# Moving the gathers of a LoRA kernel from SyncE's DMA queue to ScalarE's

### What does this kernel compute?

```python
B_sel = B[adapter_ids]; A_sel = A[adapter_ids]
Bx  = einsum('bni,bri->bnr', x, B_sel)
t   = einsum('bnr,bor->bno', Bx, A_sel)            # input of the layer below
base   = einsum('bsi,oi->bso', t, W_org)
q      = einsum('bi,ki->bk', t.mean(axis=1), Wq)
coeffs = softmax(einsum('bk,ek->be', q, lora_keys) / sqrt(K))
h      = einsum('bsi,eir->bser', t, lora_down)
delta  = einsum('be,bser,ero->bso', coeffs, h, lora_up)
y = x + base + delta
```

### Which lines change?

ScalarE, not SyncE, reads the ids and issues the eight gathers of A and then eight gathers of B, before its first copy. B gets a buffer and a semaphore for each row instead of four of each in rotation. SyncE begins with the six chunks of the weight ring, the constants and x 0, without a wait; the rest of its order stays.

```diff
-        b_sb = [sb(f"b_sb{i}", [P, C * R], F32) for i in range(SLOTS)]
+        b_sb = [sb(f"b_sb{i}", [P, C * R], F32) for i in range(NB)]
-        b_in = [sem(f"b_in{i}") for i in range(SLOTS)]
+        b_in = [sem(f"b_in{i}") for i in range(NB)]
...
-            load_w(0)
-            _, adapter = nc.values_load_multi_w_load_instructions(
-                ids[0:1, 0:NB], engines=[mybir.EngineType.SP], min_val=0, max_val=NA - 1)
-            for b in range(NB):
-                sp.dma_start(a_raw[:, b, :, :].rearrange("p c r -> p (c r)"),
-                             of_adapter(a_tab, b)).then_inc(a_in, 16)
-            for n in range(1, WRING):
+            for n in range(WRING):
                 load_w(n)
-            for b in range(SLOTS):
-                load_b(b)
             sp.dma_start(consts_sb[:, :], consts).then_inc(const_in, 16)
             sp.dma_start(selm_sb[:, :, :, :], sel_m).then_inc(const_in, 16)
+            for k in range(XP):
+                load_x(0, k)
             for n in range(WRING, C):
                 load_w(n)
-            for k in range(XP):
-                load_x(0, k)
             sp.dma_start(up_sb[:, :, :], up).then_inc(up_in, 16)
...
                 if n >= LAG and b < NB:
-                    if k == 0:
-                        load_b(b)
                     load_x(b, k)
...
-                    pe.wait_ge(b_in[b % SLOTS], (b // SLOTS + 1) * 16)
+                    pe.wait_ge(b_in[b], 16)
...
+            _, adapter = nc.values_load_multi_w_load_instructions(
+                ids[0:1, 0:NB], engines=[mybir.EngineType.Activation], min_val=0, max_val=NA - 1)
...
+            for b in range(NB):
+                act.dma_start(a_raw[:, b, :, :].rearrange("p c r -> p (c r)"),
+                              of_adapter(a_tab, b)).then_inc(a_in, 16)
+            for b in range(NB):
+                act.dma_start(b_sb[b][:, :], of_adapter(b_tab, b)).then_inc(b_in[b], 16)
             quarters(0)
```

More of the change, by code:

```diff
@@ L181, in load_w @@
                 sp.dma_start(w_ring[:, n % WRING, :], w_cat[n, :, :]).then_inc(w_in[n % WRING], 16)
[L183 to L190, removed]
             def load_x(b, k):
@@ L250, in bx @@
                     at = c % 4 * TILE
-                    mm = nc.tensor.matmul(bx_ps[at:at + R, :], b_sb[b % SLOTS][:, c * R:(c + 1) * R],
+                    mm = nc.tensor.matmul(bx_ps[at:at + R, :], b_sb[b][:, c * R:(c + 1) * R],
                                           chunks(b, c), start=(c < 4), stop=(c >= C - 4))
@@ L422, in copy_p, with of_adapter @@
                                    p_ps[j][TILE * g:TILE * (g + 1), :]).then_inc(pw_act, 1)
+            _, adapter = nc.values_load_multi_w_load_instructions(
+                ids[0:1, 0:NB], engines=[mybir.EngineType.Activation], min_val=0, max_val=NA - 1)
+            def of_adapter(table, b):
+                return table[bass.ds(adapter[b], 1), :, :, :].rearrange("a p c r -> (a p) (c r)")
+            for b in range(NB):
[3 more added lines that the diff above has]
+                act.dma_start(b_sb[b][:, :], of_adapter(b_tab, b)).then_inc(b_in[b], 16)
             quarters(0)
```

### What did one profiled run look like?

The page is one execution under the profiler, slowest core; times in us unless marked ns, Lnnn a source line. Parts: engine busy times, 40 slices in busy tenths (PEclk is TensorE's granted clock), DMA queues, the critical chain, the costliest instruction groups (busy, mean ns, idle before and its releaser), DMA issues.

```text
span 265.7 us, 2884 instructions
## 1 busy us (share of the span) xinstructions
PE 224.0 (84%) x967; PEld 70.0 (26%) x980; DVE 127.1 (48%) x243; ACT 53.0 (20%) x105; POOL 0.2 (0%) x4
## 2 busy tenths in 40 slices
PE   0089999999999949889989899899899884996970
PEld 0034444444444422211221211212222210321110
DVE  1020000000000068335888767888958971789692
ACT  1000000000000081531331422513413410423100
POOL 0000000000000000000000000000000000000000
PEclk9999999999999986968999979999799998898575
DMA  5699999998999999950699999999999999995698
GB/s 207 179 372 429 401 429 424 422 369 325 422 465 416 403 416 429 416 244 38 255 375 401 416 419 414 355 358 371 300 406 326 380 342 421 430 380 236 276 414 355
DMA packets 14265, 95.89 MB, mean 361 GB/s; under 512 B 1584, under 2 KB 3888, under 8 KB 3888
## 3 DMA queue, kind: packets, MB, share of 16 engines
q1 hardware_dynamic: 14256, 95.76, 91.1%
HBM read 62.20 MB, written 33.55 MB: 360 GB/s over the span
## 4 chain that ended last, share of the span: by engine, by line
PE 73%; DMA 8%; DVE 5%; ACT 5%; SPq 3%; issue 2%; DVEq 0%; ACTq 0%
PE y_ps L317 22%; PE m_ps L276 13%; PE bx_ps L251 11%; PE y_ps L301 9%; PE m_row_ps L290 8%; PE m_row_ps L318 5%; DMA out_y<-xs 4%; DVE xs L505 4%; DMA xs<-in_x 3%; PE x_row_ps L261 3%; SPq L202 2%; ACT m_rows L415 2%; PE m_ps L319 1%; ACT x_quarters L385 1%; SPq L205 1%
## 5 line engine op out<-in xcount | busy, mean ns | idle before, releaser
L505 DVE TENSOR_TENSOR xs<-y_ps,xs 128x512 f32 (+1 forms) x128 | 84.0, 686 | 27.6 <-PE y_ps L301 24.7
L317 PE MATMUL y_ps<-xs,a_ord 128*128 128x512 f32 x128 | 60.2, 615 | 14.2 <-DVE a_ord L516 14.2
L301 PE MATMUL y_ps<-x_rows,m_rows 128*128 128x512 bf16 x115 | 44.7, 434 | 2.4 <-DVE xs L505 2.0
L276 PE MATMUL m_ps<-up_sb,g_scaled 128*32 128x512 f32 x256 | 40.1, 714 | 3.5 <-DVE g_scaled L481 2.7
L251 PE MATMUL bx_ps<-xs,b_sb 128*16 128x512 f32 x256 | 33.3, 611 | 5.6 <-DMA xs<-in_x 4.8
L519 DVE COPY wat_sb<-m_ps 128x128 f32<-128x128 f32 x1 | 0.3, 292 | 77.8 <-PE m_ps L319 77.8
L317 PEld LDWEIGHTS y_ps<-xs,a_ord 128*128 128x128 f32 x128 | 24.1, 198 | 39.5 <-issue 39.5
L290 PE MATMUL m_row_ps<-m_part,selm_sb 32*128 32x512 bf16 x96 | 28.4, 404 | 6.4 <-ACT m_rows L415 3.7
L301 PEld LDWEIGHTS y_ps<-x_rows,m_rows 128*128 128x128 bf16 x128 | 11.3, 99 | 69.8 <-issue 34.6
L385 ACT COPY x_quarters<-bx_ps 128x512 f32<-128x512 f32 x8 | 4.7, 585 | 106.2 <-PE bx_ps L251 106.2
L415 ACT CAST m_rows<-m_row_ps 128x512 f32 (+1 forms) x32 | 18.7, 584 | 29.4 <-PE m_row_ps L290 29.4
(11 more groups left out here) (36 smaller groups left out, 79.3 us busy)
## 6 DMA issues: line engine op xcount, KB each, us to landing
xs<-in_x SPq DMA_DIRECT2D x32, 1024.0 KB, 9.5
out_y<-xs SPq DMA_DIRECT2D x32, 1024.0 KB, 9.4
xs<-in_w_cat SPq DMA_DIRECT2D x16, 1344.0 KB, 10.6
up_sb<-in_up SPq DMA_DIRECT2D x1, 4096.0 KB, 23.8
xs<-in_a_tab SPq DMA_DIRECT2D x8, 128.0 KB, 2.1
b_sb<-in_b_tab SPq DMA_DIRECT2D x8, 128.0 KB, 14.1
selm_sb<-in_sel_m SPq DMA_DIRECT2D x1, 192.0 KB, 16.2
consts_sb<-in_consts SPq DMA_DIRECT2D x1, 133.0 KB, 15.5
```

What stands on the lines that cost most here:

```text
L276: mm = nc.tensor.matmul(m_ps[TILE * j:TILE * (j + 1), :], g_scaled[:, k, :], up_sb[:, k, j * S:(j + 1) * S], start=(k == 0), stop=(k == KE ...
L301: nc.tensor.matmul(y_ps[c % NY][:, :], m_rows[:, b % 2, c * P:(c + 1) * P], x_rows_of(b), start=True, stop=True).then_inc(y_mm, 1)
L317: nc.tensor.matmul(p_ps[j][:, :], a_ord[:, c, :], w[:, j * S:(j + 1) * S], **on)
L505: nc.vector.tensor_tensor(chunks(b, c), y_ps[c % NY][:, :], chunks(b, c), ALU.add).then_inc(y_added, 1)
```

### How long did it take before?

| | before |
|---|---|
| median of 3 runs | 269.26 us |
| lowest and highest | 265.26 and 271.03 us |
| span of the profiled execution, not one of the three | 265.7 us |
| TensorE, VectorE, ScalarE busy | 84%, 48%, 20% of the span |
| DMA moved | 95.89 MB, mean 361 GB/s |

### What did the forecast say?

Until the weights are used up, the prediction took TensorE to bound the kernel, and A's landing to bound TensorE. It summed 269.3 + 9 (late A) - 1.3 (loop) = 277 us, between 266 and 287.

### What happened to the run time?

Run time went up by 6.9%.

| | before | after |
|---|---|---|
| median | 270.14 us (4 runs) | 287.37 us (4 runs) |
| lowest | 265.26 us | 282.23 us |
| ratio to before, 95% interval | | 1.069 [1.061, 1.076] |
| first matmul of the prologue | 14.23 us | 33.49 us |
| prologue ends (first matmul of `add_quarters`) | 92.89 us | 112.08 us |

The change makes the kernel 6.9% slower, which is 18 us of 265 (16 to 20 by the interval). Every kernel here has some executions that are a few per cent longer, which the ratio leaves out; the profile after is of one of these (span 289.8 us), so only its prologue is read here, and not the length of its loop.

What follows compares the result with a forecast made beforehand.

Steps and rivals of the forecast that it cites:

- TensorE starts with A's landing: Prologue: matmuls begin at 14.23 us after A's last gather lands at 13.63; any shift moves the whole prologue and the loop.
- share by bytes: Prologue, gathers of A beside bulk loads: if queues share by bytes, A's 1.05 MB needs 5 us and nothing is lost.
- by rows: Prologue: if A's 1 KB rows take turns with 10.5 KB weight rows, A lands near 24 us, about 10 us late.
- 9 us lost to the bulk loads beside the gathers: Prologue: the loss taken for A landing late beside six weight chunks and x 0, 9 us added to the time.
- add some more: Prologue: x 0 could delay A's landing beyond the about 10 us of the ring; no size given.
- 1.3 us less in the loop: Loop: four gathers of B, 0.5 MB, are removed, saving 1.3 us at 409 GB/s.
- 0.4 us from an earlier read of the ids: Start of the kernel: SyncE's first weight issue no longer precedes the ids, which removes 0.4 us.
- The strongest rival: Prologue: gathers get through beside the bulk as quickly as today; only 0.4 and 1.3 us stay, 267.5 us; no separate chance.

### Why was the prediction right in its direction and wrong in its size?

The main cause: the eight gathers of A, moved to ScalarE's queue, had to take turns row by row with the bulk loads that SyncE now issues at once. From 12 to 33 us the two queues moved 1147 and 1148 rows, with 1.04 and 7.62 MB. A landed at 32.90 us instead of 13.63, TensorE began its first matmul at 33.49 us instead of 14.23, and the prologue, busy without a gap in both kernels, ended 19.2 us later. The median time was 287.37 us against 270.14, and the ratio 1.069 [1.061, 1.076], or 18 us of 265. With all bulk loads but the first weight chunk held back until A had landed, and x 0 (the tokens of the first batch row) back behind the weights, the gathers still on ScalarE's queue, A landed at 13.23 us and the ratio was 0.999 [0.994, 1.004].

- **TensorE starts with A's landing, and a shift of it moves everything after it.** Right: a landing 19.27 us later gave a start 19.26 us later and an end of the prologue 19.19 us later, and nearly all of it stayed in the time.
- **The loads can share by bytes (nothing lost) or by rows (A late).** Sharing by rows was the case: equal counts of rows at 1.04 against 7.62 MB. With the same weights loaded in rows of 2.6 KB instead of 10.5, the counts were again nearly equal (1240 and 1256 from 10 to 20.4 us), now at 1.14 against 3.00 MB, and A landed at 20.52 us.
- **The step that failed is the size of one term: 9 us lost to the bulk loads beside the gathers, measured 19.3.** The prediction had A land with the ring's end, near 24 us and 10 us late, let x 0 "add some more" without a number, and then took 9 us, less than its own case of rows. That leaves some 810, fewer than A's turns, so A went on to pay for rows of x 0. With x 0 alone put back behind the weights A landed at 26.64 us: the ring and the constants cost 13.0 us, x 0 another 6.3. The forecast of 277 us was 1.029 of the time before, where 1.069 was measured; the median after, 287.37 us, lies just past the upper end of 287, and 10 us above the forecast.
- **1.3 us less in the loop, from four gathers of B.** Not shown. With the gathers and the buffers of B as changed and the bulk held back, the interval of 0.994 to 1.004 holds anything from 1.7 us less to 1 us more.
- **0.4 us from an earlier read of the ids.** The first gather did go out 0.96 us earlier, at 6.92 instead of 7.88 us, but this was lost in the 19 us at the other end of the gathers. With the bulk held back A did land 0.40 us earlier than before (13.23 against 13.63 us), too little to see in the time.
- **The strongest rival, gathers that get through as quickly beside the bulk, at 267.5 us**, would have needed a landing near 13 us, and the trace has 32.90.

The Trainium skill, page "DMA: Bandwidth & Descriptors", section "Queues, rings and completion order", says that each DMA engine goes round between the queue rows that have work, a packet at a time. The counts of 1148 and 1147 agree with taking turns. The page's typical packet is 9 to 17 descriptors; the totals don't tell a turn of one row from one of several on both sides, and the cost, a row for a row, is the same. Its section "Issuing engines are not separate DMA queues" says that DMAs of several engines run on the same 16 DMA engines and interleave; the ratio of 0.999 for gathers on ScalarE's queue with the bulk held back agrees that the second queue brings no speed of its own.

### What carries over to other kernels?

A small load that gates the first matmul was not made urgent here by a queue of its own. Where two queues share the DMA engines, count the rows, not the bytes, that the other queue has waiting, and price each of its own rows with one of theirs. Hold the bulk back until the small load is through (here that cost nothing, 0.999 of the time before), or load the bulk in shorter rows, which won back less (1.020 with rows of 2.6 KB, after 1.069). And keep a transfer that is needed late, here x 0, behind those that are needed early on the same queue: ahead of the seventh weight chunk it cost a gap of 4.4 us as soon as A was on time.

### What did the runs show of the hardware that was not expected?

That the alternation is so exact: 1148 to 1147 with rows of up to 10.5 KB, 1256 to 1240 with rows of 2.6 KB. And that the second queue was slow to get its first turn. The DMA queues of the kernel after from 9 to 10 us:

```profile
DMA packets 54, 0.43 MB, mean 430 GB/s; under 512 B 14, under 2 KB 14, under 8 KB 14
## 3 DMA queue, kind: packets, MB, share of 16 engines
q1 hardware_dynamic: 54, 0.43, 104.2%
```

ScalarE had issued its first gather at 6.92 us, and not one row of its queue had moved by 10 us. With SyncE's loads held back behind the first weight chunk, whole gathers landed a median 2.3 us after their issue. With the weights in rows of 2.6 KB the first gather went out at 6.32 us and its first row passed after 9.5 us, so shorter rows did not shorten this wait. What holds the first turn back for 3 us, and how much of the 19.3 us it makes, was not tried.
